# Key parts turned by one crossbar DMA per 512-key block, with a running value maximum and values loaded first

**Trace summary.** How to read it: one execution, slowest core, us unless ns; L and a number is a source line. 1 busy time by engine, 2 the same in 40 slices (tenths; PEclk the granted TensorE clock), 3 DMA queues, 4 the chain that set the end, 5 groups by cost and what they waited for, 6 DMA issues and landing times.

```text
span 7248.6 us, 213057 instructions
## 1 busy us (share of the span) xinstructions
PE 6603.5 (91%) x61013; PEld 3635.5 (50%) x61013; DVE 6335.7 (87%) x12133; ACT 5992.7 (83%) x10619; POOL 5379.6 (74%) x5955
## 2 busy tenths in 40 slices
PE   4888699999999999999999999999999999993999
PEld 2444255555555555555545555555455545552776
DVE  3888799999999999999999999999999999993111
ACT  1444499999999999999999999999999999992222
POOL 0444399989998999899989998899898989990000
PEclk9999799999999999999999999999999999995999
DMA  2555565676557655755565567555655665552000
GB/s 72 164 168 161 135 117 117 117 132 116 116 116 130 119 118 114 132 115 116 116 130 117 117 114 133 118 116 114 130 117 119 111 135 116 116 111 65 3 3 3
DMA packets 2584782, 811.64 MB, mean 112 GB/s; under 512 B 2441206, under 2 KB 2560550, under 8 KB 2584390
## 3 DMA queue, kind: packets, MB, share of 16 engines
q1 hardware_dynamic: 2584518, 808.44, 54.5%
HBM read 125.66 MB, written 79.54 MB: 28 GB/s over the span
## 4 chain that ended last, share of the span: by engine, by line
ACT 34%; PE 22%; issue 18%; DVE 9%; ACTq 2%; SPq 1%; DMA 1%; POOL 1%; DVEq 0%; POOLq 0%
ACT R L928 33%; DVE MX L1122 8%; PE PS L709 6%; PE PS L699 6%; PE PS L805 4%; PE PS L821 3%; PE PS L718 2%; ACT OA L910 1%; ACTq L927 1%; SPq L438 1%; PE PS L813 1%; POOL RB L553 0%; DMA VS<-v_values 0%; ACTq L910 0%; PE PS L784 0%
## 5 line engine op out<-in xcount | busy, mean ns | idle before, releaser
L1122 DVE TENSOR_REDUCE MX<-PS 128x1 f32<-128x482 f32 (+1 forms) x9653 | 5549.8, 650 | 124.0 <-PE PS L699 123.6
L928 ACT ACTIVATE R<-PS,BS 128x1024 uint8<-128x1024 f32 (+1 forms) x4600 | 5394.3, 1200 | 156.1 <-PE PS L709 150.6
L553 POOL TENSOR_SCALAR RB<-X 128x1024 bf16<-128x1024 uint8 x4600 | 4741.7, 1045 | 631.6 <-PE PS L718 380.5
L699 PE MATMUL PS<-arena,QP 128*128 128x482 bf16 (+1 forms) x9653 | 3509.7, 371 | 120.1 <-DVE MX L1122 97.9
L709 PE MATMUL PS<-arena,QP 128*128 128x512 bf16 x9200 | 2736.9, 379 | 26.1 <-ACT R L928 17.7
L718 PEld LDWEIGHTS PS<-VB,RB 128*128 128x128 bf16 x36800 | 1579.6, 96 | 1052.3 <-ACT OA L910 240.8
L718 PE MATMUL PS<-VB,RB 128*128 128x32 bf16 x36800 | 1635.6, 177 | 198.0 <-ACT OA L910 162.1
L699 PEld LDWEIGHTS PS<-arena,QP 128*128 (+1 forms) x9653 | 915.5, 96 | 1038.4 <-DVE MX L1122 647.5
L709 PEld LDWEIGHTS PS<-arena,QP 128*128 (+1 forms) x9200 | 664.7, 97 | 787.4 <-ACT R L928 553.2
L928 ACT ACTIVATION_READ_ACCUMULATOR R<-PS,BS 128x1 f32 x4600 | 996.9, 217 | 0.0
L1238 DVE SCALAR_TENSOR_TENSOR VS<-PS,VS 128x176 f32<-128x176 f32 x234 | 93.8, 401 | 417.4 <-ACT VS L956 417.4
(11 more groups left out here) (115 smaller groups left out, 2131.6 us busy)
## 6 DMA issues: line engine op xcount, KB each, us to landing
k_parts<-arena SPq DMA_DIRECT2D x45, 1024.0 KB, 6.4
X<-R SPq DMA_TRANSPOSE x2300, 3.1
VS<-v_values SPq DMA_DIRECT2D x45, 576.0 KB, 6.0
arena<-k_parts SPq DMA_DIRECT2D x44, 526.0 KB, 3.9
arena<-k_parts SPq DMA_DIRECT2D x40, 578.5 KB, 4.0
arena<-in_ctx SPq DMA_DIRECT2D x45, 512.0 KB, 7.0
v_values<-arena SPq DMA_DIRECT2D x45, 512.0 KB, 3.3
QP<-q_parts SPq DMA_DIRECT2D x9, 800.0 KB, 5.3
```

Source lines behind the costliest of these rows:

```text
L553: pool.tensor_scalar(RB[h][:, :].rearrange("w (b j q) -> w b j q", b=4, j=2), TT[s][:, at:at + CH // 2].bitcast(U8).rearrange("w (b q j) - ...
L699: nc.tensor.matmul(bank(4 + i % 3)[:, 0:n], QP[:, bass.ds(qb, P)], KT[:, side * NK + at:side * NK + at + n], start=True, stop=True).then_i ...
L928: nc.scalar.activation(R[k % RING][:, at:at + w], bank(2 * slot, 2)[:, 0:w], ACT.Exp, bias=BS[:, u, 0:1], scale=BS[:, u, 1:2], accum_out=Z ...
L1122: nc.vector.tensor_reduce(MX[:, par * DA + d:par * DA + d + 1], ap, axis=A_AXIS, op=ALU.max).then_inc(a_used, 1)
```

**Old kernel.**

| what | before |
|---|---|
| profiled execution, its own time | 7250.61 us |
| span of the profile | 7248.6 us |
| busy PE / DVE / ACT / POOL | 91 / 87 / 83 / 74 % |
| granted TensorE clock, mean share of 2.4 GHz | 0.975 |
| L881 ScalarE copies of turned keys, 200 to 900 us | 191.3 us in 352 instructions (one form) |
| values quantised by VectorE (L1108, L1110) | from 771.62 us; first maxima after it at 791.23 us |
| first exponential (L928) | 822.98 us |

**Task.**

```python
def _fq_sym(x, axis):
    s = jnp.max(jnp.abs(x), axis=axis, keepdims=True) / 127.0
    s = jnp.maximum(s, 1e-08)
    return jnp.clip(jnp.round(x / s), -127.0, 127.0) * s      # forward value
kv = (cond @ Wkv + bkv).reshape(1, -1, 2, H, hd)
k, v = kv[:, :, 0], kv[:, :, 1]
...
k = _fq_sym(k, axis=-1)      # per key and head
v = _fq_sym(v, axis=2)       # per column, over all keys
attn = softmax(einsum('bhqd,bhkd->bhqk', q, k))
attn = _fq_unsigned(attn, axis=-1)
out = einsum('bhqk,bhkd->bhqd', attn, v)
return out.reshape(B, N, C) @ Wp + bp
```

**Modification.** Each block's `KN` (128 x 4,096 bf16, 1 MB) goes to `KO` by one `dma_start_transpose`, issued by the sync engine between the value store and the key store; TensorE's 32 transposes and ScalarE's 8 copies are gone. So that keys come out in order, TensorE computes the keys from contiguous context rows and the values from strided ones, in matmuls of 256 columns in place of 512. ScalarE makes the first bf16 part of the keys (GpSimd then waits for ScalarE) and the absolute values; VectorE keeps an elementwise running maximum of these, reduced once at the end. Context turns alternate between two pairs of PSUM banks. The first pair's values are loaded ahead of its keys and queries. The attention and expert stages keep their instructions.

```diff
                 sp.dma_start(Vd[:, 0:parts, bass.ds(b, 1), 0:n].rearrange("p w b n -> w p (b n)"),
                              VST[s][0:parts, :].rearrange("w (p n) -> w p n", p=PAIRS)[:, :, 0:n]).then_inc(v_out[s], 16)
 
+            def turn_keys(b, s):
+                sp.wait_ge(kn_ok, b + 1)
+                apart(sp)
+                if not isinstance(b, int) or b >= 2:
+                    sp.wait_ge(k_out[s], (b // 2) * 16)
+                    apart(sp)
+                sp.dma_start_transpose(KO[s].rearrange("r (n w) -> r n w", w=P), KN[s]).then_inc(k_turned[s], 16)
+
             def store_keys(b, s):
                 n = KL if isinstance(b, int) and b == NB - 1 else BANK
-                sp.wait_ge(ktc_ok, (b + 1) * PAIRS)
+                sp.wait_ge(k_turned[s], (b // 2) * 16 + 16)
                 sp.dma_start(Kd[:, :, bass.ds(b * BANK, n)].rearrange("p r n -> r p n"),
                              KO[s].rearrange("r (p n) -> r p n", p=PAIRS)[:, :, 0:n]).then_inc(k_out[s], 16)
 
...
                 load_ctx(i + 2, i % 2)
                 if i >= 1:
                     store_values(i - 1, (i - 1) % 2)
+                if i >= 2:
+                    turn_keys(i - 2, i % 2)
             with sp.Fori(0, (NB - 6) // 2) as i2:
                 for s in (1, 0):
                     i = i2 * 2 + (4 - s)
                     load_ctx(i + 2, s)
                     store_values(i - 1, 1 - s)
+                    turn_keys(i - 2, s)
                     store_keys(i - 3, 1 - s)
             for i in range(NB - 3, NB + 3):
                 if i + 2 < NB:
                     load_ctx(i + 2, i % 2)
                 if i <= NB:
                     store_values(i - 1, (i - 1) % 2)
+                if i < NB + 2:
+                    turn_keys(i - 2, i % 2)
                 store_keys(i - 3, (i - 3) % 2)
 
             for s in range(2):
...
                         load_keys_piece((s * 2 + (side + 1)) % PAIRS, 1 - side, i)
                     turn_bytes(m, k)
 
+            for i in range(V_PIECES):
+                load_values_piece(0, i)
             sp.dma_start(KT[:, 0:NK], Kd[0:1, :, :].rearrange("a r n -> r (a n)")).then_inc(kq_in, 16)
             load_queries(0, 0)
-            for i in range(V_PIECES):
-                load_values_piece(0, i)
             all_rounds(sp, round_)
 
 
...
             def turn(b, s):
 
                 pe.wait_ge(cx_in[s], (b // 2) * 16 + 16)
-                if not isinstance(b, int) or b >= 1:
-                    pe.wait_ge(ctc_ok, b)
+                if not isinstance(b, int) or b >= 2:
+                    pe.wait_ge(ctc_ok, b - 1)
                 for j in range(4):
                     for c in range(2):
-                        n = 2 * j + c
-                        last = nc.tensor.transpose(bank(0, 2)[:, n * P:n * P + P],
+                        n = c * 4 + j
+                        last = nc.tensor.transpose(bank(4 * s, 2)[:, n * P:n * P + P],
                                                    CX[s][:, j * D + c * P:j * D + c * P + P], identf[:, :])
                 last.then_inc(ct_ok, 1)
 
...
                     if not isinstance(b, int) or b > 0:
                         pe.wait_ge(kv_used, b * 4 + (j - 3))
                     for c in range(2):
-                        n = 2 * j + c
-                        last = nc.tensor.matmul(bank(KV_BANKS[j]), CT[s][:, n * P:n * P + P], WKV[:, c * 2 * D:(c + 1) * 2 * D],
-                                                start=c == 0, stop=c == 1)
+                        n = c * 4 + j
+                        nc.tensor.matmul(bank(KV_BANKS[j])[:, 0:D], CT[s][:, n * P:n * P + P],
+                                         WKV[:, c * 2 * D:c * 2 * D + D], start=c == 0, stop=c == 1)
+                    for c in range(2):
+                        two = CT[s].rearrange("d (n a x) -> d n a x", a=P, x=2)[:, c * 2 + j // 2, :, j % 2]
+                        last = nc.tensor.matmul(bank(KV_BANKS[j])[:, D:2 * D], two,
+                                                WKV[:, c * 2 * D + D:(c + 1) * 2 * D], start=c == 0, stop=c == 1)
                     last.then_inc(kv_ok, 1)
-
-            def turn_keys(b, s):
-                pe.wait_ge(kn_ok, b + 1)
-                for p in range(PAIRS):
-                    if not isinstance(b, int) or b > 0 or p >= 2:
-                        pe.wait_ge(ktc_ok, b * PAIRS + (p - 1))
-                    for j in range(4):
-                        last = nc.tensor.transpose(bank(4 + p % 2).bitcast(BF16)[:, j * P:j * P + P],
-                                                   KN[s][:, (j * PAIRS + p) * P:(j * PAIRS + p + 1) * P], identb[:, :])
-                    last.then_inc(kt_ok, 1)
 
             pe.wait_ge(wkv_in, 32)
             pe.wait_ge(qtc_ok, 2 * NT)
...
                 act.wait_ge(ct_ok, b + 1)
                 if not isinstance(b, int) or b >= 2:
                     act.wait_ge(kv_ok, (b - 1) * 4)
-                nc.scalar.activation(CT[s], bank(0, 2), ACT.Copy).then_inc(ctc_ok, 1)
+                nc.scalar.activation(CT[s], bank(4 * s, 2), ACT.Copy).then_inc(ctc_ok, 1)
 
             def copy_keys(b, s):
-                w, pairs = (WL, 1) if isinstance(b, int) and b == NB - 1 else (P, 2)
+                act.wait_ge(kd_ok, b + 1)
                 if not isinstance(b, int) or b >= 2:
-                    act.wait_ge(k_out[s], (b // 2) * 16)
-                for p in range(PAIRS):
-                    act.wait_ge(kt_ok, b * PAIRS + (p + 1))
-                    nc.scalar.activation(
-                        KO[s].rearrange("r (p b w j) -> r p b w j", p=PAIRS, b=2, j=2)[:, p, 0:pairs, 0:w, :],
-                        bank(4 + p % 2).bitcast(BF16)[:, 0:4 * P].rearrange("r (b j w) -> r b w j", b=2, j=2)[:, 0:pairs, 0:w, :],
-                        ACT.Copy).then_inc(ktc_ok, 1)
+                    apart(act)
+                    act.wait_ge(k_turned[s], (b // 2) * 16)
+                nc.scalar.activation(KN[s].rearrange("w (n d) -> w n d", d=64)[:, :, 0:HD],
+                                     KDQ[s].rearrange("w (n d) -> w n d", d=HD), ACT.Copy).then_inc(kh_ok, 1)
+
+            def copy_values(b, s):
+                act.wait_ge(v_ok, b + 1)
+                if not isinstance(b, int) or b >= 2:
+                    apart(act)
+                    act.wait_ge(va_used, b - 1)
+                nc.scalar.activation(VA[s], VST[s], ACT.Abs).then_inc(va_ok, 1)
 
             for b in range(3):
                 copy_ctx(b, b % 2)
+            copy_values(0, 0)
             for b in (2, 3):
                 copy_ctx(b + 1, 1 - b % 2)
                 copy_keys(b - 2, b % 2)
+                copy_values(b - 1, 1 - b % 2)
             with act.Fori(0, (NB - 6) // 2) as b2:
                 b = b2 * 2 + 4
                 for s in range(2):
                     copy_ctx(b + (s + 1), 1 - s)
                     copy_keys(b + (s - 2), s)
+                    copy_values(b + (s - 1), 1 - s)
             copy_ctx(NB - 1, 1)
             for b in range(NB - 4, NB):
                 copy_keys(b, b % 2)
+                if b + 1 < NB:
+                    copy_values(b + 1, 1 - b % 2)
 
 
             def heads_out(item, pair, tile):
...
             dve.sem_inc(qs_ok, 1)
 
 
-            v.then(nc.vector.memset(VM, 0.0))
+            v.then(nc.vector.memset(VMX, 0.0))
             dve.wait_ge(wkv_in, 32)
+
+            def value_maxima(b, s, w, rows):
+
+                vmx, va = (t.rearrange("w (p j n) -> w p j n", p=PAIRS, j=4)[0:w, :, 0:rows, :] for t in (VMX, VA[s]))
+                dve.wait_ge(va_ok, b + 1)
+                v.then(nc.vector.tensor_tensor(vmx, vmx, va, ALU.max))
+                dve.sem_inc(va_used, 1)
 
             def quantise_keys(b, s):
                 last = isinstance(b, int) and b == NB - 1
-                w, rows = (WL, 2) if last else (P, 4)
+                w = WL if last else P
                 vst = VST[s].rearrange("w (p j n) -> w p j n", p=PAIRS, j=4)
+                kb = KB.rearrange("w (p j n) -> w p j n", p=PAIRS, j=4)
                 if not isinstance(b, int) or b >= 2:
                     dve.wait_ge(v_out[s], (b // 2) * 16)
+                    apart(dve)
+                    dve.wait_ge(va_ok, b - 1)
+                    apart(dve)
                 for j in range(4):
                     dve.wait_ge(kv_ok, b * 4 + (j + 1))
                     kv = bank(KV_BANKS[j])
-                    nc.vector.tensor_tensor(KB[:, j * D:(j + 1) * D], kv[:, 0:D], BKV[:, 0:D], ALU.add)
-                    v.then(nc.vector.tensor_tensor(vst[0:w, :, j, :], kv[0:w, D:2 * D].rearrange("w (p n) -> w p n", p=PAIRS),
-                                                   BKV[0:w, D:2 * D].rearrange("w (p n) -> w p n", p=PAIRS), ALU.add))
-                    dve.sem_inc(kv_used, 1)
+                    nc.vector.tensor_tensor(kb[:, :, j, :], kv[:, 0:D].rearrange("w (p n) -> w p n", p=PAIRS),
```

(53 more changed lines are left out.)

**Outcome.** Change in run time: -0.36%.

The changed kernel took 7216.47 us (median of 9 runs, 7206.63 to 7226.60), against 7241.54 us before: ratio 0.9964, 95% interval 0.9954 to 0.9974. It is 25 us faster; the forecast was 67 us slower, with a chance of 0.25 for faster.

The account below looks back on a forecast made before the run. The prediction took the sync queue's loop of key turn and store to bound the key stage at 14.0 us a block: 7241.5 + 79 (44 blocks x 1.8) - 12 (load order), about 7308 us, range 7180 to 7440.

Parts of the forecast that it names:

- the price of a 1 MB turn: Key stage, sync queue: a 1 MB crossbar transpose issues in 8 to 9 us, four times 2.27 us for 256 KB.
- the forecast loop: Key stage: 8.5 us turning, 0.4 issue, 5 to 6 landing make 14 to 15 us a block; 14.0 taken.
- The prediction's own other side: Key stage: cheaper turn issue or hidden landing lets VectorE set 10.8 us blocks, gaining 62 us, 7167 us; faster had 0.25.
- The engines' side: Key stage: with work taken off TensorE, ScalarE and VectorE, the engines alone allow 10 to 11 us a block.
- The load order: End of key stage: values loaded first give 17 us back, less 5 us for last turn and store: 12 us.
- TensorE's lower clock: Slow-side risk: a TensorE that idles more might be granted its lower clock; no separate size or chance given.

**Why the prediction was wrong, and where it was right.**

**The main cause of the outcome.** The kernel is 25 us faster chiefly because the first pair's values are loaded ahead of its keys: with that order alone put back, the changed kernel took 7233.25 in place of 7216.47 us, and its first exponential came 17.4 us later. The key stage gives the smaller part: changed as it is, but with the old load order, the kernel was 8 us faster than before (ratio 0.9989, interval 0.9980 to 0.9999). In the traces it is 0.4 us a block over 45 blocks, about 18 us, and a start 1.5 us earlier, less 3.7 us for a longer last block and less 5.2 us by which the rest of the run was longer, which no run explains: some 11 us are left.

**The step that failed: the price of a 1 MB turn.** The forecast of 67 us slower rested on a loop in which the turn of a block waits for the key store of two blocks earlier. The prediction took 2.27 us for a 256 KB turn from a row of the attention stage, eight turns in 18.14 us, and so 8 to 9 us for 1 MB; with the store's landing (issue to arrival) that made a loop of 14 to 15 us a block. But that row is merged: it runs from the first start to the last end and counts the waits between. The source view of that line in the kernel before gives the durations themselves (minimum/median/maximum ns) and the landing, and the sync queue's waits from 2000 to 2300 us (us in total, times, longest) give the remainder:

```profile
L438 SPq DMA_TRANSPOSE X<-R x2300: 1231/1232/3482, 825.6 to 6515.2; - x192
...
DMA to landing us min/median/max: 3.0/3.1/7.4
```

```profile
SPq L334 <- ACT R L928: 115.9, 113, 2.4
```

A turn issues in 1.23 us, and then the queue waits for ScalarE, 1.03 us on average. Scaled by size as the prediction scaled it, four times 1.23 is 4.9 us, and the 1 MB turn measured 4.8 us. That the scaling came out is partly luck: a 512 KB turn, with half of each turn's bytes moved, issued in 1.7 to 2.0 us and not in 2.5, so issue does not simply grow with size. With the right term the forecast loop is 4.9 + 0.4 + 5 to 6 = 10 to 11 us, under the 11.85 us of VectorE's block. The loop exists as described: with GpSimd's split cut to a sixteenth of its columns, the turn did wait for the store of two blocks earlier and the block was 11.02 us. In the changed kernel it is hidden, since the turn waits for GpSimd instead (94.0 us in 23 waits, 4.1 us each); turning only half of the bytes left the kernel at 7210.65 us. The prediction's own other side, VectorE setting the block, is what happened, though not with the 62 us that it gave for it, and not by the reason that it gave, a 1 MB turn much cheaper than four small ones: it costs as much as four, and the small ones cost about half of what was read.

**The engines' side was too good as well.** The prediction gave VectorE 10 to 11 us a block once it lost a reduction and a cast. It got 11.85 us, in place of 12.25 us before, and was busy for 95% of it. The savings were there: 2.36 us of reduction and small maximum and 0.69 us of cast left the block, and eight additions that now run without a wait between pairs take 2.74 us (508.89 to 511.63 us) in place of 3.66 us (500.58 to 504.24 us before), a part that the prediction overlooked. That is 4.0 us. Against it stand 2.0 us for the running maximum, of which 0.77 us is standing still, and 1.59 us by which the 64-element scale instruction grew. What is left is the 0.4 us. So about 2.4 us a block go into waiting beside GpSimd. With GpSimd's work cut to a sixteenth both instructions fell to their own lengths (1.23 and 0.20 us) and the kernel took 7177.95 us. And with the old reduction put back the block was just as long (11.83 us, 7220.28 us): the running maximum is shorter on paper, 1.23 us against 2.38 us for the reduction and its small maximum, and worth nothing here. It stands still for 0.77 us where the reduction does not, and the scale instruction stands still 0.23 us longer beside it (1.77 against 1.54 us); the last 0.15 us are not accounted for.

The Trainium skill, "SBUF — State Buffer", section "Who interferes with whom", says that a VectorE instruction with two SBUF inputs, or one in a two-port mode such as `tensor_scalar` can take, contends for a shared port pair with a GpSimd instruction that reads SBUF, that the one that comes second waits for the whole instruction of the first, and that `tensor_reduce` does not contend. The trace agrees: 1.99 against 1.23 us, 1.77 against 0.20 us, and 1.94 us before and 1.95 us after for the reduction. The rows show the waits and not the port.

**The load order was sized right.** Forecast were 17 us given back and 5 us lost to the last block's turn and store, 12 us net. Measured in the traces: 16.2 us, 3.7 us, and 12.5 us net from the end of the stage to the first exponential (84.9 to 72.4 us).

**The clock.** TensorE's lower clock, named as a risk, did come: the mean granted clock from 400 to 700 us fell from 0.98 to 0.85 of 2.4 GHz. TensorE had no work from 519 to 521 us, for example, and from 521 to 527 us it was granted 0.50, the 1.2 GHz level, before it was back at 1.00 from 528 us. No cost shows in the block: TensorE waited 56 us of the 300 us for VectorE, and with half of each turn's bytes moved the granted clock was 0.91 and the shorter of two blocks was as long (11.7 us). A cost elsewhere is not excluded: of the nine runs the fastest had the highest mean clock (7206.63 us at 0.973) and the slowest the lowest (7226.60 us at 0.966).

**What to carry to other kernels.**

A merged timeline row is a span, not a cost: before an issue or an instruction is multiplied, take its own minimum and median, and see what the queue waited for in between. When work is moved off an engine, look at what the remaining instructions will then run beside: VectorE instructions with two SBUF inputs, or even a tiny scalar operation, can wait until a GpSimd instruction ends, so compare them by where they fall in the block and not by their length alone. A DMA share near or over 100% is not yet a bound; cut the bytes and see whether the period moves.

**What the runs showed that was not expected.**

- The DMA share of the key stage reads 103.5% with the turn and 80.5% with half of it, and the block is 11.7 to 12.2 us and 11.7 us long. A share over 100% here was no sign that the queue was the pace.
- One small instruction can cost the most per element in its block: 64 elements a partition took 1.77 us beside GpSimd and 0.20 us without.
- The wait goes both ways. GpSimd's 1.05 us conversion (L546) took 1.79 us in the changed kernel, because VectorE's running maximum was let in ahead of it; with the old reduction in place of that maximum it took 1.04 us again.
- A turn's landing grew more slowly than its size: 3.1 us for 256 KB in the attention stage, 4.3 us for 512 KB and 6.7 us for 1 MB in the key stage. The queue carried other traffic beside each of them, so the size is not the only difference.
